# Softmax sums gathered into 16 columns, inverted by one instruction, spread back by transfers

## The edit

After a unit, three transfers take the place of most of VectorE's work. The four rows of sums that differ (one of each head, 512 long) are gathered into a tile of 128 partitions by 16 columns; VectorE inverts this tile with one instruction; the result is stored to memory, and four transfers read it back, each to the 32 rows of one head. SyncE issues all of them, between its loads and stores, at steps 4, 6 and 7 behind the unit's end. GpSimd's multiply waits for the last of them, and ScalarE's copy of the sums gets a wait for an earlier multiply.

```diff
-    INVERT_AT = (5, 7, 8, 9)
+    GATHER_AT, INVERT_AT, SPREAD_AT = 4, 5, 7
+    RC = HG * BLK // P
     NORM_AT = 10
...
+            def gather_sums(sp, u):
+                sp.wait_ge(s_cp, u + 1)
+                sp.dma_start(s_in[u % 2][:], s_sb[u % 2][0:P:HD, :].rearrange("h (i c) -> h i c", c=RC)
+                             ).then_inc(s_gathered[u % 2], 16)
+
+            def store_recips(sp, u):
+                sp.wait_ge(rc_done, u + 1)
+                sp.dma_start(r_all[u * HG:(u + 1) * HG, :].rearrange("h (i c) -> (h i) c", c=RC), r_out[u % 2][:]
+                             ).then_inc(r_stored[u % 2], 16)
+
+            def spread_recips(sp, u):
+                sp.wait_ge(r_stored[u % 2], (u // 2 + 1) * 16)
+                for h in range(HG):
+                    sp.dma_start(s_sb[u % 2][h * HD:(h + 1) * HD, :],
+                                 r_all[u * HG + h:u * HG + h + 1, :].broadcast_to([HD, BLK])
+                                 ).then_inc(r_spread[u % 2], 16)
...
+                    u = unit_ended(x - GATHER_AT)
+                    if u is not None:
+                        gather_sums(sp, u)
+                    u = unit_ended(x - INVERT_AT - 1)
+                    if u is not None:
+                        store_recips(sp, u)
+                    u = unit_ended(x - SPREAD_AT)
+                    if u is not None:
+                        spread_recips(sp, u)
                     u = unit_ended(x - NORM_AT - 1)
                     if u is not None:
                         store_o(sp, u)
...
-                        pool.wait_ge(rc_done, (u + 1) * TT)
+                        pool.wait_ge(r_spread[u % 2], (u // 2 + 1) * HG * 16)
...
+                        if u >= 2:
+                            act.wait_ge(on_done, u - 1)
                         nc.scalar.activation(s_sb[u % 2][:], s_ps[:], ACT.Copy).then_inc(s_cp, 1)
...
-                            for piece in range(TT):
-
-                                u = unit_ended(x - INVERT_AT[piece])
-                                if u is not None:
-                                    dve.wait_ge(s_cp, u + 1)
-                                    sums = s_sb[u % 2][:, piece * P:(piece + 1) * P]
-                                    nc.vector.reciprocal(sums, sums).then_inc(rc_done, 1)
+                            u = unit_ended(x - INVERT_AT)
+                            if u is not None:
+                                dve.wait_ge(s_gathered[u % 2], (u // 2 + 1) * 16)
+                                if u >= 2:
+                                    dve.wait_ge(r_stored[u % 2], u // 2 * 16)
+                                nc.vector.reciprocal(r_out[u % 2][:], s_in[u % 2][:]).then_inc(rc_done, 1)
```

More of the change, by code:

```diff
@@ L507, in _, with attention @@
                                 transposes(n + 1, range(2, ET))
-def attention(nc, q_hi, q_lo, k_hi, k_lo, v_all, ctx_t):
+def attention(nc, q_hi, q_lo, k_hi, k_lo, v_all, ctx_t, r_all):
     NG = B * G
@@ L613, in attention @@
         s_sb = [sb(f"s_sb{s}", [P, BLK]) for s in range(2)]
+        s_in = [sb(f"s_dense{s}", [P, RC]) for s in range(2)]
+        r_out = [sb(f"r_dense{s}", [P, RC]) for s in range(2)]
         o_n = [sb(f"o_norm{s}", [P, BLK]) for s in range(2)]
@@ L648, in attention @@
         on_done = sem("o_norm_done")
+        s_gathered = [sem(f"s_gathered{s}") for s in range(2)]
+        r_stored = [sem(f"r_stored{s}") for s in range(2)]
+        r_spread = [sem(f"r_spread{s}") for s in range(2)]
         with nc.Block() as block:
@@ L1088, in build_program @@
     project_and_ffn(nc, x, w_t, b_o, mu_r, mu_k, *split, v_all, part)
-    attention(nc, *split, v_all, ctx_t)
+    attention(nc, *split, v_all, ctx_t, scratch("r_all", [B * G * NB * HG, BLK]))
     project_out(nc, ctx_t, w_o, part, out)
```

## What the kernel has to compute

```python
scores = jnp.einsum('bhqd,bhkd->bhqk', q, k)
scores = jnp.where(causal, scores, -jnp.inf)
attn = jax.nn.softmax(scores / np.sqrt(HEAD_DIM), axis=-1)
ctx = jnp.einsum('bhqk,bhkd->bhqd', attn, v)
return jnp.einsum('bsa,oa->bso', ctx, W_o) + b_o
```

## Baseline

| What | Before |
|---|---|
| median of three runs | 3506.79 us (3504.61 to 3517.21) |
| profiled execution, its own time | 3502.68 us |
| span of its trace | 3501.0 us |
| TensorE matmuls busy, whole span | 3396.4 us (97%) |
| TensorE busy from 1700 to 2200 us | 496.44 of 500 us, at granted clock 1.00 |
| VectorE busy from 1700 to 2200 us | 397.74 of 500 us |
| reciprocals (L848) | 256 instructions, 238.2 us, mean 938 ns |
| multiply by the inverse (L760), 1100 to 3200 us | 59 instructions, 75.7 us |

### Its profile

The page is one execution under the profiler, slowest core; times in us unless marked ns, Lnnn a source line. Parts: engine busy times, 40 slices in busy tenths (PEclk is TensorE's granted clock), DMA queues, the critical chain, the costliest instruction groups (busy, mean ns, idle before and its releaser), DMA issues. The chain is left out here.

```text
span 3501.0 us, 51040 instructions
## 1 busy us (share of the span) xinstructions
PE 3396.4 (97%) x18640; PEld 2095.0 (60%) x18640; DVE 2300.8 (66%) x4925; ACT 1734.1 (50%) x3363; POOL 1951.9 (56%) x709
## 2 busy tenths in 40 slices
PE   7999999999999799999999999999999999999699
PEld 6887887887887344544554554554554554554287
DVE  6554555555455687787787787787787787786122
ACT  4333333333333156666666666666666666666421
POOL 1212121211122377787787777777787787787743
PEclk9999999999999699999999999999999999999899
DMA  5343234333423723313313313313313313300277
GB/s 159 109 136 94 85 118 130 91 90 117 128 88 94 145 54 73 80 43 73 82 40 73 82 40 73 82 40 73 83 40 73 83 40 73 82 19 10 81 264 253
DMA packets 219739, 314.50 MB, mean 90 GB/s; under 512 B 17632, under 2 KB 84192, under 8 KB 219488
## 3 DMA queue, kind: packets, MB, share of 16 engines
q1 hardware_dynamic: 211040, 294.46, 31.6%
q10 hardware_dynamic: 8448, 16.78, 1.3%
HBM read 176.43 MB, written 134.22 MB: 89 GB/s over the span
## 5 line engine op out<-in xcount | busy, mean ns | idle before, releaser
L749 POOL TENSOR_TENSOR probs<-probs 128x2048 f32<-128x2048 f32 (+3 forms) x432 | 1556.6, 3605 | 507.5 <-ACT probs L770 484.6
L770 ACT ACTIVATE probs<-scores_t 128x512 f32<-128x512 f32 (+3 forms) x2560 | 1229.3, 535 | 858.6 <-PE scores_t L887 449.2
L820 DVE TENSOR_REDUCE m_part<-scores 128x1 f32<-128x512 f32 x1536 | 953.5, 681 | 210.0 <-PE scores L873 206.0
L873 PE MATMUL scores<-k_stack,q_stack 96*128 96x512 f32 (+2 forms) x2560 | 1035.6, 409 | 34.8 <-DMA v_group<-v_all 18.6
L887 PE MATMUL scores_t<-q_stack,k_stack 97*128 97x512 f32 (+2 forms) x2560 | 1005.1, 398 | 10.8 <-ACT probs L770 6.0
L887 PEld LDWEIGHTS scores_t<-q_stack,k_stack 97*128 97x128 f32 x2560 | 484.8, 190 | 538.9 <-ACT probs L770 271.5
L825 DVE CUSTOM_DVE_ANT_0 junk<-scores,tri 128x128 f32<-128x128 f32 (+3 forms) x1024 | 466.1, 488 | 224.4 <-PE scores L873 208.5
L901 PE MATMUL o_ps<-probs,v_group 128*32 128x512 f32 (+3 forms) x5120 | 600.9, 541 | 0.4 <-ACT probs L770 0.4
L873 PEld LDWEIGHTS scores<-k_stack,q_stack 96*128 96x128 f32 x2560 | 502.0, 197 | 116.3 <-DVE m_part L820 42.4
L210 POOL TENSOR_TENSOR x_block<-x_block,bias 128x512 f32<-128x512 f32 x68 | 137.6, 2051 | 625.6 <-DVE xn L328 625.6
L464 PE MATMUL ring<-a_hi,w_hi 128*128 128x512 f32 x768 | 305.0, 397 | 7.1 <-DVE f_out L438 3.0
(11 more groups left out here) (86 smaller groups left out, 3290.4 us busy)
## 6 DMA issues: line engine op xcount, KB each, us to landing
q_stack<-q_hi SPq DMA_DIRECT2D x128, 256.0 KB, 4.5
k_stack<-k_hi SPq DMA_DIRECT2D x128, 256.0 KB, 6.2
x_block<-in_x SPq DMA_DIRECT2D x17, 1024.0 KB, 6.5
q_hi<-st_hi SPq DMA_DIRECT2D x64, 256.0 KB, 2.6
q_lo<-st_lo SPq DMA_DIRECT2D x64, 256.0 KB, 3.3
k_hi<-st_hi SPq DMA_DIRECT2D x64, 256.0 KB, 3.5
k_lo<-st_lo SPq DMA_DIRECT2D x64, 256.0 KB, 4.3
v_all<-v_st SPq DMA_DIRECT2D x64, 256.0 KB, 2.3
```

The costliest lines, as they stand in the source:

```text
L749: nc.gpsimd.tensor_tensor(acc[:, :, col:], acc[:, :, col:], tile[:, :, col:], ALU.add)\
L770: nc.scalar.activation(pr[BUF[x]][:, h, col:], sT[(x * HG + h) % NS][:, col:], ACT.Exp, scale=SCALE).then_inc(ex_done, 1)
L820: nc.vector.tensor_reduce(dst, mx[s][:], AX_X, ALU.max).then_inc(mx_freed, 1)
L873: nc.tensor.matmul(dst[:, 0:w], qs[(g * NB + j) % NQ][0:QK_ROWS, h, r * P:(r + 1) * P], ks[g % 2][0:QK_ROWS, h, c * BLK:c * BLK + w], star ...
```

## Timing with the edit

Run time went up by 0.83%.

The changed kernel took 3541.02 us (median of five runs, 3535.37 to 3545.82) beside 3509.05 us for the kernel before (median of five): a ratio of 1.0083 over all these runs, 95% interval 1.0061 to 1.0104. It is slower by 0.8%. The profiled execution took 3541.64 us, its span is 3539.9 us.

What follows compares the result with a forecast made beforehand. The prediction took TensorE to bound attention (busy 496.44 of 500 us). It summed 3507 minus 8 us of gain plus about 9 us for the late gather to a forecast of 3508 us, range 3490 to 3550.

Steps and rivals of the forecast that it cites:

- the sum: Whole kernel: 3507 minus 8 plus about 9 us, so no change that can be measured; 3508 us predicted.
- TensorE bounds attention: In attention TensorE is busy 496.44 of 500 us, so most of VectorE's 238.2 us of reciprocals lies beside the path.
- The gain: TensorE's waiting for VectorE's maxima in attention, 11.1 us in 35 waits, mostly goes: about 5 to 11 us saved.
- The late gather: Where the row maxima's four SyncE issues stand ahead, the gather lands near 1747 us, 2 to 3 us late.
- 10 to 15 units of 64 late by 1 us beyond the buffers, 10 to 15 us: VectorE stands still for the gather, TensorE's three buffers cover part; the estimated loss is 10 to 15 us.
- The strongest way to the other side: Gather late in nearly every unit, sharing a queue with loads; TensorE waits 1 us in each of 64: about 3565 us.
- The way back: Store, wait, four issues and landing after the inversion take some 8 us of about 15, so the multiply is not late.

## Looking back

### Why the prediction named the cause and missed the size

The prediction was 3508 us, no measurable change, with a chance of 0.26 for slower by over 0.5%; the changed kernel took 3541.02 us, inside the range of 3490 to 3550, but slower by 0.8% and so not the likeliest case. The mechanism was right in kind; one term of the sum was too small, and one was missing.

The main cause: SyncE issues in program order, and in each group of heads the wait for a row of maxima and its four issues stand ahead of the gather of the sums. The gather goes out 4.1 us late, VectorE stands still for 1.67 us at the inversion, and TensorE, which bounds attention, for 1.42 us. With only the gather moved ahead of those issues the kernel took 3496.92 us: 44 us less by the medians, 37 us (1.1%) when each is compared with the runs of the kernel before beside it. With only the inversion one step later it took 3495.73 us.

Point by point:

- That TensorE bounds attention, so that most of the 238 us of reciprocals lies beside the path, was right. VectorE lost 194 us of busy time; where nothing waited late, the kernel gained 8 to 9 us beside the kernel before.
- The gain was put at 5 to 11 us, from TensorE's waits for maxima. With the gather first these waits fell from 11.1 to 0.4 us, the unit of 8 steps from 26.4 to 25.8 us and that of 12 steps from 38.2 to 37.9. That the whole kernel's gain lies in the range is in part luck: by the profiles the steady units (from the fourth copy of a context to the 62nd) took 14 us less, and about 4 us ahead of them and 3 us behind them were lost. TensorE's waits for ScalarE's exponentials rose from 2.5 to 11.1 us (about 0.74 us once in each group, where ScalarE's copy of the context has waited for GpSimd's multiply), which the prediction did not name.
- The late gather was predicted as 2 to 3 us, from the four issues that begin at 1741.74 us in the trace before and from transfers that land 2.3 to 2.6 us after their issue; it was 1.67 us. The wait of 1.6 us for the row of maxima ahead of the issues is contained in that start, though it is not named. The gather's data were there sooner, 1.88 us after the issue began.
- "10 to 15 units of 64 late by 1 us beyond the buffers, 10 to 15 us" is the term that was mis-sized. The sum then took about 9 us for it, less than the term itself gives; with 10 to 15 it would have come to 3509 to 3514 us. The count of units came out (15 in the steady part), but the prediction did not derive it. The 1 us was too small: the buffers covered nothing. With the gather first and VectorE held by added reductions for 1.31 us longer, the unit of 8 steps grew by 1.4 us (25.8 to 27.2); the changed kernel's wait of 1.67 us lengthened it by 1.7 us (25.8 to 27.5), 25 us in 15 units.
- The clock was not in the sum at all. After six of the 15 pauses in the profile TensorE ran at half clock (a granted clock of 0.50), for 3.4 us at four of them and 6.8 us at two, and the unit took 29.0 or 30.5 us instead of 27.5: four times 1.5 and twice 3.0 make 12 us. Together with the 25 us this is nearly all of the 38 us by which the steady units of the changed kernel are longer than with the gather first. That the half clock goes with the pause and not with the late gather was shown with the gather first and VectorE held: for 1.55 us with the inversion (3520.72 us, no such stretch between 1250 and 3200 us) and for about 1.87 us (3544.6 us, eight of them).
- The strongest way to the other side, a gather late in nearly every one of the 64 units and about 3565 us, lay outside the stated range. It did not happen: VectorE waited for the gather once in each group of four units.
- The way back (store, four spreads) was in time in the steady part, as predicted: in the whole trace GpSimd waits for a spread once, 9.8 us at the last unit. There the last multiply starts 16.1 us after the copy of the last context instead of 12.5, so 3.6 us.
- Left open: by the profiles the changed kernel is 39 us longer than the kernel before, of which the steady units hold 24, and 4 us lie ahead of them and 11 behind. The first units ended about 4 us later than before in all but one of the profiles with the transfers, beside a stretch of about 14 us or more at half clock that lasts from or through 1205 us; in the one without that stretch they did not. Behind the steady units, apart from the 3.6 us, the last two units took 3 us more, and the output projection, which was not changed, took from 184 to 189 us in the profiles. None of these was tried by itself.

### What to carry to other kernels

An engine with idle time is free only as long as it is never late by more than the buffers to the bounding engine hold, and here they held nothing: 1.67 us of VectorE's waiting lengthened a unit by 1.7 us. Look at the slack of the place where a new wait stands, not at the busy share. A transfer that someone waits for goes ahead of every wait and issue of its queue that is not as urgent, or its reader goes a step later; with either the loss of 0.8% became a gain of 0.2 to 0.3% here. The Trainium skill, "DMA: Bandwidth & Descriptors", section "Rules for kernel authors", says it as issuing early and waiting late, and these runs agree: about 40 us lay between the gather issued behind the four issues and ahead of them.

### What the runs showed that was not expected

A pause of TensorE has a price that jumps. Fifteen pauses of 1.13 us, made by holding VectorE for 1.55 us in each group, left the granted clock at 1.00. Of the pauses of 1.4 to 1.8 us, in the changed kernel and with VectorE held 0.32 us longer, six, eight and nine of 15 were followed by half clock, at other places in another execution of the same kernel, and the kernel with the longer hold took 24 us more than with the shorter. Length alone does not tell which: with the longer hold all 15 pauses were of 1.46 or 1.47 us and eight of them were followed by half clock, while in the changed kernel one of 1.76 us was not. What decides there is open.
